# Second pass over a 5120 x 5120 matrix: one half of the columns loaded by rows and transposed on TensorE, the other half turned on VectorE

**Profile.** The page is one execution under the profiler, slowest core; times in us unless marked ns, Lnnn a source line. Parts: engine busy times, 40 slices in busy tenths (PEclk is TensorE's granted clock), DMA queues, the critical chain, the costliest instruction groups (busy, mean ns, idle before and its releaser), DMA issues.

```text
span 1059.0 us, 17760 instructions
## 1 busy us (share of the span) xinstructions
PE 917.1 (87%) x7062; PEld 614.6 (58%) x7062; DVE 407.3 (38%) x416; ACT 270.3 (26%) x422; POOL 99.7 (9%) x182
## 2 busy tenths in 40 slices
PE   6889999999999999999999999997766666566665
PEld 4566666666666666666666667784434344343443
DVE  1122222222222222222222237358665465565664
ACT  1333333333333333333333334410000000000000
POOL 3210000000000000000000016301101101101012
PEclk9999999999999999999999999869988888888877
DMA  8545565555555556555555352499999999999991
GB/s 226 153 139 179 179 186 172 178 178 178 178 178 178 179 178 188 171 178 178 178 178 177 116 100 51 86 238 323 318 318 295 284 260 289 284 287 289 296 277 26
DMA packets 161457, 213.01 MB, mean 201 GB/s; under 512 B 17964, under 2 KB 120468, under 8 KB 161428
## 3 DMA queue, kind: packets, MB, share of 16 engines
q1 hardware_dynamic: 139312, 160.11, 52.3%
q10 hardware_dynamic: 22116, 52.49, 18.0%
HBM read 211.26 MB, written 1.31 MB: 201 GB/s over the span
## 4 chain that ended last, share of the span: by engine, by line
PE 67%; DMA 25%; DVE 3%; SPq 2%; issue 1%; ACT 1%; POOL 1%; ACTq 0%; POOLq 0%; DVEq 0%
DMA raw<-in_adj_dram 25%; PE ps L681 20%; PE ps L690 19%; PE ps L711 16%; PE ps L844 3%; DVE tt L640 2%; PE ps L813 2%; SPq L217 2%; PE ps L665 1%; PE ps L789 1%; PE ps L776 1%; PE ps L781 1%; PE ps L698 1%; PE ps L654 1%; PE ps L758 1%
## 5 line engine op out<-in xcount | busy, mean ns | idle before, releaser
L844 PE MATMUL ps<-tt,Zm 128*64 128x256 f32 x1600 | 223.6, 441 | 114.4 <-DVE tt L640 113.1
L334 ACT COPY AT<-ps 128x1024 f32<-128x1024 f32 x200 | 202.7, 1013 | 365.8 <-PE ps L681 306.5
L530 DVE TENSOR_TENSOR hT<-hT,ps 128x512 f32<-128x512 f32 x200 | 137.5, 687 | 373.2 <-PE ps L711 373.2
L640 DVE STREAM_TRANSPOSE tt<-raw 128x2560 f32<-128x2560 f32 x80 | 222.5, 2822 | 139.4 <-DMA raw<-in_adj_dram 122.4
L844 PEld LDWEIGHTS ps<-tt,Zm 128*64 128x64 f32 x1600 | 137.5, 159 | 194.1 <-issue 112.3
L681 PE MATMUL ps<-ident,raw 128*128 128x128 f32 x1600 | 221.1, 282 | 2.0 <-DVE out_sel L564 2.0
L690 PE MATMUL ps<-raw,E 128*64 128x256 f32 x1600 | 220.4, 397 | 0.0
L681 PEld LDWEIGHTS ps<-ident,raw 128*128 128x128 f32 x1600 | 173.6, 142 | 75.8 <-issue 75.2
L711 PE MATMUL ps<-AT,y 128*64 128x256 f32 x1600 | 204.1, 380 | 0.4 <-DVE y L524 0.4
L711 PEld LDWEIGHTS ps<-AT,y 128*64 128x64 f32 x1600 | 114.5, 138 | 58.0 <-issue 0.7
L690 PEld LDWEIGHTS ps<-raw,E 128*64 128x64 f32 x1600 | 98.2, 138 | 61.5 <-issue 31.8
(11 more groups left out here) (77 smaller groups left out, 336.7 us busy)
## 6 DMA issues: line engine op xcount, KB each, us to landing
raw<-in_adj_dram SPq DMA_DIRECT2D x200, 512.0 KB, 3.5
raw<-in_adj_dram SPq DMA_DIRECT2D x80, 640.0 KB, 24.0
raw<-in_adj_dram ACTq DMA_DIRECT2D x80, 640.0 KB, 16.8
out_dram<-X SPq DMA_DIRECT2D x20, 64.0 KB, 26.2
X<-in_x_dram SPq DMA_DIRECT2D x1, 512.0 KB, 7.5
X<-in_x_dram SPq DMA_DIRECT2D x1, 384.0 KB, 8.8
X<-in_x_dram SPq DMA_DIRECT2D x1, 256.0 KB, 6.6
X<-in_x_dram SPq DMA_DIRECT2D x1, 128.0 KB, 2.3
```

The costliest lines, as they stand in the source:

```text
L334: act.copy(AT[:, g, :, :], ps[:, b0:b0 + CH, :]).then_inc(at_ready, 1)
L530: dve.tensor_tensor(cols, cols, ps[:, BANK_P2 + g % 2, :], ALU.add).then_inc(h_added, 1)
L640: dve.transpose(tt[:, v % TBUF, :, :].rearrange("p j (b r) -> p j b r", r=BLK), blocks).then_inc(tt_made, 1)
L844: ins = pe.matmul(acc(m)[half:half + D, :], Zm[:, k, :], tt[:, v % TBUF, i, :], start=(k < 2), stop=(k >= SETS - 2))
```

**Timings so far.**

- median of 3 executions: 1058.79 us (1048.80 to 1061.53)
- profiled execution, its own time: 1060.78 us
- its span in the trace: 1059.0 us
- TensorE busy / VectorE busy / ScalarE busy: 917.1 / 407.3 / 270.3 us
- longest shares of the chain that ended last: TensorE 67%, DMA 25%

**Task.**

```python
h = adj @ (adj.T @ e)                       # first pass
x = layernorm(x + layernorm_affine(h) + res)
XB = x @ B.T                                # 5120 x 64
u_comm = adj @ XB - adj.sum(1, keepdims=True) * XB   # second pass
x = layernorm(x + tanh(concat([x, t]) @ W1 + b1) @ W2 + b2 + u_comm)
```

**Change tried.** The left 2560 columns of a row block are loaded as two rows of 10 KB per partition, in one transfer issued by SyncE. TensorE transposes their 128 x 128 tiles into five PSUM banks, ScalarE copies these to `nt` (`keep_nt`), and TensorE adds them one batch later (`add_rows`). The right 2560 columns are loaded by quarters and turned on VectorE as before, with two `tt` buffers instead of three. `Zm` of the left half is copied straight from the `Z` products, so only the right half goes through `xS` and `make_zm`.

```diff
-TBUF = 3
-ZB = 8
+TBUF = 2
+NBUF = 2
+BATCHES = SETS_P // TJ          # 2
+HALF = N // 2
+ZB2 = 5
-BANK_OUT = 1
+BANK_OUT = 0
+BANK_NT = 1
+NT_SPLIT = 2
...
+        def load_rows(eng, m):
+            rows = adj[m * ROWS2:(m + 1) * ROWS2, 0:HALF].rearrange("(t p) c -> p t c", p=P)
+            eng.dma_start(by_rows(m), rows).then_inc(raw2_rows[m % 2], 16)
+        def load_quarter(eng, m, q, landed):      # of the right half
+            eng.dma_start(raw2[q * BLK:(q + 1) * BLK, 2 * (m % 2) + 1, :, :], quarter(m, q)).then_inc(landed[m % 2], 16)
         def wait_slot(eng, n):
             if n >= SLOTS:
-                eng.wait_ge(tt_made, TPP * (n - SLOTS + 1))
+                m = n // PIECES - 2
+                if n % PIECES:
+                    eng.wait_ge(tt_made, BATCHES * (m + 1))
+                else:
+                    eng.wait_ge(nt_turned, 2 * BATCHES * (m + 1))
...
 # SyncE
-            for n in range(PIECES * NG2):
-                wait_slot(sp, n)
+            for m in range(NG2):
+                wait_slot(sp, 2 * m)
+                load_rows(sp, m)
+                wait_slot(sp, 2 * m + 1)
                 for q in (0, 1):
-                    load_quarter(sp, n, q, raw2_sp[n % SLOTS])
+                    load_quarter(sp, m, q, raw2_sp)
...
 # ScalarE
+            def load_quarters(m):
+                wait_slot(act, 2 * m + 1)
+                for q in (2, 3):
+                    load_quarter(act, m, q, raw2_act)
+            load_quarters(0)
+            load_quarters(1)
...
+            def keep_nt(v):
+                if v >= NBUF:
+                    act.wait_ge(nt_read, 2 * (v - NBUF + 1))
+                for u in range(2):
+                    b0, b1 = (0, NT_SPLIT) if u == 0 else (NT_SPLIT, TJ // 2)
+                    act.wait_ge(nt_turned, 2 * v + u + 1)
+                    act.copy(nt[:, v % NBUF, 2 * b0:2 * b1, :].rearrange("p (b s) r -> p b (s r)", s=2),
+                             ps[:, BANK_NT + b0:BANK_NT + b1, :]).then_inc(nt_made, 1)
...
-            for m in range(2, NG2):
-                for c in range(PIECES):
-                    load_piece(m * PIECES + c)
-                finish(m - 2)
-            finish(NG2 - 2)
+            for m in range(NG2):
+                if m >= 2:
+                    load_quarters(m)
+                keep_nt(2 * m)
+                if m:
+                    copy_acc(m - 1)
+                keep_nt(2 * m + 1)
+                if m:
+                    finish(m - 1)
+            copy_acc(NG2 - 1)
             finish(NG2 - 1)
...
 # TensorE
+            def turn_rows(m, h):
+                v = m * BATCHES + h
+                if h == 0:
+                    pe.wait_ge(raw2_rows[m % 2], 16 * (m // 2 + 1))
+                for j in range(TJ):
+                    if v and j in (0, 2 * NT_SPLIT):
+                        pe.wait_ge(nt_made, 2 * v - 1 + (j > 0))
+                    for t in range(G2):
+                        ins = pe.transpose(ps[:, BANK_NT + j // 2, (j % 2 * G2 + t) * P:(j % 2 * G2 + t + 1) * P],
+                                           by_rows(m)[:, t, (h * TJ + j) * P:(h * TJ + j + 1) * P], ident[:, :])
+                    if j in (2 * NT_SPLIT - 1, TJ - 1):
+                        ins.then_inc(nt_turned, 1)
...
             for m in range(NG2):
-                ... (four batches of ten sets, each behind tt_made)
+                for h in range(BATCHES):
+                    turn_rows(m, h)
+                    if h == 1 and m:
+                        turn_out(m - 1)
+                    add_quarters(m, h)          # waits for tt_made, ten sets of the right half
+                    if m or h:
+                        add_rows(m * BATCHES + h - 1)   # waits for nt_made, ten sets of the left half
+            add_rows(BATCHES * NG2 - 1)
             turn_out(NG2 - 1)
```

More of the change, by code:

```diff
@@ L148, in build @@
             tt = sb("tt", [P, TBUF, TJ, ROWS2], scope=second)
+            nt = sb("nt", [P, NBUF, TJ, ROWS2], scope=second)
             Z = sb("Z", [P, T, D], scope=second)
             Zm = sb("Zm", [P, SETS, D], scope=second)
-            xS = sb("xS", [D, SETS, Q, BLK], scope=second)
+            xS = sb("xS", [D, SETS_P, Q, BLK], scope=second)
             a = sb("a", [P, 2, G, D], scope=second)
@@ L194, in build @@
         zm_mm, zm_copied = sem("zm_mm"), sem("zm_copied")
-        raw2_sp = [sem(f"raw2_sp{c}") for c in range(SLOTS)]
-        raw2_act = [sem(f"raw2_act{c}") for c in range(SLOTS)]
+        raw2_rows = [sem(f"raw2_rows{c}") for c in range(SLOTS // 2)]
+        raw2_sp = [sem(f"raw2_sp{c}") for c in range(SLOTS // 2)]
+        raw2_act = [sem(f"raw2_act{c}") for c in range(SLOTS // 2)]
         tt_made, tt_read = sem("tt_made"), sem("tt_read")
+        nt_turned, nt_made, nt_read = sem("nt_turned"), sem("nt_made"), sem("nt_read")
         acc_copied, o_turned, ot_made = sem("acc_copied"), sem("o_turned"), sem("ot_made")
@@ L209, in build, with by_rows, quarter @@
         RSTD_SCALE = float(D) ** 0.5
-        def quarter(n, q):
-            m, c = n // PIECES, n % PIECES
-            rows = adj[m * ROWS2:(m + 1) * ROWS2, (c * Q + q) * QW:(c * Q + q + 1) * QW]
+        def load_rows(eng, m):
+            rows = adj[m * ROWS2:(m + 1) * ROWS2, 0:HALF].rearrange("(t p) c -> p t c", p=P)
+            eng.dma_start(by_rows(m), rows).then_inc(raw2_rows[m % 2], 16)
+        def by_rows(m):
+            return raw2[:, 2 * (m % 2), :, :].rearrange("p b c -> p (b c)").rearrange("p (t c) -> p t c", c=HALF)
+        def quarter(m, q):
+            rows = adj[m * ROWS2:(m + 1) * ROWS2, HALF + q * QW:HALF + (q + 1) * QW]
             return rows.rearrange("(b r) c -> r b c", r=BLK)
-        def load_quarter(eng, n, q, landed):
-            eng.dma_start(raw2[q * BLK:(q + 1) * BLK, n % SLOTS, :, :], quarter(n, q)).then_inc(landed, 16)
+        def load_quarter(eng, m, q, landed):
+            eng.dma_start(raw2[q * BLK:(q + 1) * BLK, 2 * (m % 2) + 1, :, :], quarter(m, q)).then_inc(landed[m % 2], 16)
         def wait_slot(eng, n):
             if n >= SLOTS:
-                eng.wait_ge(tt_made, TPP * (n - SLOTS + 1))
+                m = n // PIECES - 2
[3 more added lines that the diff above has]
+                    eng.wait_ge(nt_turned, 2 * BATCHES * (m + 1))
             else:
@@ L229, in set_runs @@
             runs, b = [], 0
-            while b < G * Q:
-                c, rest = divmod(g * G * Q + b, Q * SETS_P)
-                q, j = divmod(rest, SETS_P)
+            while g >= NG // 2 and b < G * Q:
+                q, j = divmod((g - NG // 2) * G * Q + b, SETS_P)
                 end = min(G * Q, b + SETS_P - j)
-                runs.append((b, end, c * SETS_P + j, q))
+                runs.append((b, end, j, q))
                 b = end
@@ L290, in store @@
                 sp.dma_start(out_v[:, m * G2:(m + 1) * G2, :], R[:, m * G2:(m + 1) * G2, :]).then_inc(stored, 16)
-            for n in range(PIECES * NG2):
-                wait_slot(sp, n)
+            for m in range(NG2):
+                wait_slot(sp, 2 * m)
+                load_rows(sp, m)
+                wait_slot(sp, 2 * m + 1)
                 for q in (0, 1):
-                    load_quarter(sp, n, q, raw2_sp[n % SLOTS])
-                if n % PIECES == PIECES - 1 and n // PIECES >= 4:
-                    store(n // PIECES - 4)
+                    load_quarter(sp, m, q, raw2_sp)
+                if m >= 4:
+                    store(m - 4)
             for m in range(NG2 - 4, NG2):
@@ L372, in _ @@
                     act.copy(Z[:, tiles, :], zv).then_inc(z_copied, 1)
+                    if g < NG // 2:
+                        act.copy(Zm[:, tiles, 0:D - 1], zv[:, :, 0:D - 1]).then_inc(zm_copied, 1)
                     act.wait_ge(hid_mm, g + 1)
@@ L378, in _, with copy_acc @@
                     act.activation(hid[:, :], ps[:, BANK_HID, :], ACT.Tanh, bias=hbias[:, 0:1]).then_inc(hid_made, 1)
-            def load_piece(n):
-                wait_slot(act, n)
+            def load_quarters(m):
+                wait_slot(act, 2 * m + 1)
                 for q in (2, 3):
[L383 to L387, removed]
+                    load_quarter(act, m, q, raw2_act)
+            load_quarters(0)
+            load_quarters(1)
+            for b in range(SETS_P // ZB2):
                 act.wait_ge(zm_mm, b + 1)
[L389 to L394, removed]
+                act.copy(Zm[:, SETS_P + b * ZB2:SETS_P + (b + 1) * ZB2, 0:D - 1],
+                         ps[:, BANK_ZM + b % 2, 0:ZB2 * D].rearrange("p (s d) -> p s d", d=D)[:, :, 0:D - 1]).then_inc(zm_copied, 1)
+            def keep_nt(v):
[6 more added lines that the diff above has]
+                             ps[:, BANK_NT + b0:BANK_NT + b1, :]).then_inc(nt_made, 1)
+            def copy_acc(m):
+                act.wait_ge(nt_read, 2 * BATCHES * (m + 1))
+                act.wait_ge(tt_read, 2 * BATCHES * (m + 1))
                 if m >= 2:
@@ L397, in finish @@
```

(45 more changed lines are left out.)

**Outcome.** Run time went up by 18.9%.

The changed kernel takes 1253.63 us, the median of 4 runs (1250.73 to 1256.02), against 1054.13 us for the kernel before in the same comparison: a ratio of 1.1886, 95% interval 1.1793 to 1.1978. That is 199.5 us more, inside the forecast range (1150 to 1270) and 38.6 us above the forecast of 1215. Ratios and their intervals leave out executions that took over 1.5% longer than the fastest of the same kernel.

The account below looks back on a forecast made before the run. The second pass, load-bound before, was to be bound by a loop through ScalarE's late quarter loads: links sum to 26.5 us, 8.7 more per block, over eighteen blocks 157 us, so 1215 us, range 1150 to 1270.

Parts of the forecast that it names:

- the bytes and TensorE's added work: Second pass: bytes unchanged; 40 added TensorE transposes per block, 5.5 us at 138 ns, still fit under the loads.
- VectorE's halved work: Second pass: VectorE's transposes, 2.82 us each, are halved, but were not the limit.
- the loop and its links: Second pass, once per block: ScalarE's late quarter loads close a loop of 26.5 us, 8.7 more than a block takes before.
- output product to ScalarE's request: Finish on block m-2, from the output product to the last square, before ScalarE's loads: 3.0 us per block.
- request to VectorE's start: ScalarE's quarters: 1.7 us load start, then 8.9 us for 2.62 MB at 295 GB/s, shared with SyncE's rows.
- first VectorE transpose: One VectorE transpose of the landed quarters inside the loop: 2.8 us per block.
- 40 product instructions, low clock first: TensorE's add_quarters and add_rows, at the low clock after idling: 7.3 us per block, against 4.8 without it.
- 20 transposes: TensorE's second batch of transposes, the loop's last link: 2.8 us per block.
- a loop near 30 us: Case in the second pass: larger row packets crowd ScalarE's quarters out, and the loop nears 30 us.
- The other side: Quarters land in time, whole rows raise loads to 315 GB/s: about 1038 us; faster by over 2% 0.04, within 2% 0.03.

**Why the prediction was right, and which term was too small.**

**The main cause.** ScalarE issues its two quarters of a row block too late: behind the copies and the finish that wait for TensorE's second batch of transposes of the block before. TensorE cannot reach the second batch of the next block until these quarters have landed and VectorE has turned them, so request, transfer, VectorE and TensorE stand in one closed loop, 28.7 us per block (17 loops from 737.36 to 1225.52 us) where a block took some 18 us before (5.24 MB at 290 GB/s, 760 to 1000 us). With nothing changed but this request, made one block earlier, the kernel took 1082.98 us instead of 1253.63, and the loss against the kernel before fell from 199.5 to 33.8 us. With nothing but ScalarE's loads put behind the finish in the kernel before, that kernel took 1195.15 us (one execution) instead of 1049.18.

**Right: the bytes and TensorE's added work are not what decides.** The prediction held that TensorE with its transposes would still fit under the loads. In the changed kernel the transposes took 98.2 us, waited for no load, and TensorE was busy only 55% of the pass (760 to 1200 us). With ScalarE's loads a block earlier all that work was still there, and all but 33.8 us of the loss went away. VectorE's halved work (222.5 to 111.5 us) brought nothing, as forecast: it waits for loads.

**Right: the loop and its links.** Forecast and measured, per block, from one output product (950.71) to the next (980.25):

| link | forecast us | measured us |
|---|---|---|
| output product to ScalarE's request | 3.0 | 3.4 (to 954.09) |
| request to VectorE's start | 1.7 + 8.9 | 13.8 (to 967.91) |
| first VectorE transpose | 2.8 | 3.0 (to 970.91) |
| 40 product instructions, low clock first | 7.3 | 7.1 (to 978.01) |
| 20 transposes | 2.8 | 2.2 (to 980.25) |
| sum | 26.5 | 29.5 |

**Too small: the time from ScalarE's request to VectorE's start.** The forecast put 10.6 us there: 1.7 us for the start of a load, an estimate from loads of the first pass, and 8.9 us for ScalarE's 1.31 MB, sharing evenly with SyncE's rows at 295 GB/s. It took 13.8. What SyncE's queue (q1) and ScalarE's (q10) moved from 954 to 956 us, 956 to 958 and 966 to 968 (packets, MB, share of the 16 engines):

```profile
q1 hardware_dynamic: 81, 0.83, 99.4%
...
q1 hardware_dynamic: 80, 0.82, 96.2%
q10 hardware_dynamic: 11, 0.03, 3.5%
...
q10 hardware_dynamic: 61, 0.12, 16.2%
```

ScalarE asked at 954.09. The packets of the trace put its first one at 957.6, 3.5 us after the request, and the end of its last one at 966.9, 1.0 us before VectorE starts. So the start took 3.5 us instead of 1.7, and the 1.0 us at the end was not in the sum at all. The transfer itself took 9.3 us, close to the 8.9 forecast, but by luck: SyncE's queue moved 1.8 MB meanwhile, not 1.31, and the two together 335 GB/s, not 295. Why the first packet left so late was not isolated. It left 3.5 us after the request where SyncE had asked for 3.93 MB 3.2 us before; 1.7 us after it where both asked at once; and 1.0 us after it ahead of the last block, when SyncE had nothing left to load. There VectorE started 8.6 us after ScalarE's request: the company of SyncE's loads costs some 5 us of each loop.

The prediction also had a loop near 30 us, if the larger row packets crowd the quarters out. The loop came near that length, but the size of the packets is not why. With the rows cut into packets of 2560 bytes the kernel took 1257.68 us (one execution), and VectorE started 17.2 us after SyncE's request; it was 17.0 us in the changed kernel, and 17.0 with ScalarE's request moved up to SyncE's. That move gained some 7 us at most (1246.15 us). The early transfer took 14.1 us, as the engines took packets from the two queues in turn and a row packet carries four times the bytes: 49 packets with 0.50 MB against 51 with 0.13 MB in two microseconds.

The Trainium skill, "DMA: Bandwidth & Descriptors", section "Queues, rings and completion order", says that an engine goes round the queues it has work for, packet by packet. The trace of the kernel with the request moved up agrees, with its 49 and 51 packets.

**The clock.** The granted clock in the second pass (760 to 1000 us) fell from 0.86 to 0.76. After idling 12.83 us TensorE ran 20 product instructions in 4.54 us, at the lower of its two levels (granted clock 0.50 from 968 to 972 us), where 20 took 2.38 us at the upper one. The forecast had this in its 7.3 us; it is part of the loop, in which TensorE idles each time.

**The other side** was that the quarters land in time and whole rows raise the rate of the loads, to some 315 GB/s, a figure for which the prediction gave no row. Nearly alone, the rows did run at 419 GB/s, from 954 to 958 us. But the engines then stand still for nearly half of the loop (share 0.54 to 0.57), and with the loads a block earlier the pass averaged 274 GB/s against 290 before.

**Open.** With the request a block earlier the kernel is still 3.2% slower than before (34 us). About 21 us of it are, by estimate, the lower mean rate of the loads, 274 against 290 GB/s over 105 MB. That rate has pauses in it (share 0.93 against 1.05). In one of them, from 888 to 900 us, SyncE's request for the next rows came only at 897.30, behind TensorE's second batch of transposes; whether all are of this kind was not isolated, nor what the transposes, the copies and the two `tt` buffers cost by themselves. Putting the quarters ahead of the rows made it worse (1100.75 and 1115.68 us).

**What to carry to other kernels.**

When an engine that issues loads is given waits on another engine's late work, look where the load now stands in its program: a request that moves by one iteration can close a loop through every engine, and the profile then shows no engine full and long waits for "DMA" that are really waits for the request. Put the request ahead of whatever depends on the consumer, at least one whole block before its use, and check with the timeline that the issue, not only the landing, comes early. With several queues, reckon the load asked last by all the bytes asked before it: here its quarters were in when all but 0.1 to 0.6 MB of 5.24 had moved.

**What the runs showed of the hardware that was not expected.**

The rate of the loads went mainly by how many partitions were being written. Two stretches of the changed kernel, the first with SyncE's rows (128 partitions) nearly alone, the second with quarters of both queues (64 partitions each, together 128):

```profile
954.00:958.00 4.00, 4.00 (x38) 3.03 (x32) 0.00 (x0) 1.60 (x5) 1.34 (x4) 1.00 1.00 419
962.00:966.00 4.00, 0.00 (x0) 0.00 (x0) 0.00 (x0) 0.00 (x0) 0.00 (x0) 0.58 1.04 355
```

They moved 419 and 355 GB/s. In the kernel before with late loads one queue's quarters alone, on 64 partitions, moved 199 GB/s, with the engines shown as full (1.05) all the same. Those quarters come in packets of 2560 bytes, but the packets are not the reason: with the rows cut into packets of the same size, SyncE's queue alone, on 128 partitions, moved 398 GB/s from 958 to 960 us.

```profile
DMA packets 327, 0.80 MB, mean 398 GB/s; under 512 B 16, under 2 KB 16, under 8 KB 327
...
q1 hardware_dynamic: 327, 0.80, 103.0%
```

A full share of the transfer engines is therefore no sign of a full rate: loads that write only half of the partitions need those of the other half beside them, at the same time.

The Trainium skill, "SBUF — State Buffer", section "Door 1: The DMA port swizzle", says that the rate depends on how many of 16 ports the partitions reach, and that partitions 0 to 63 reach eight of them, as do 64 to 127. The 199 GB/s against 355, 398 and 419 agree with that.
